# Cells moved out of the gelu stretches, other gaps in the norm chains, and the weight and bias of the expert tokens applied at their split

### What does this kernel compute?

```python
x = x + retention(layernorm(x))
x = x + ffn(layernorm(x))
x = x + scan(layernorm(x))
x = x + ffn(layernorm(x))

def ffn(x):
    h = x + attention(layer_norm(x, ln1_w, ln1_b), w_qkv, b_qkv, w_o, b_o)   # 16 heads of 8 channels, softmax
    return h + moe(layer_norm(h, ln2_w, ln2_b), w_gate, w1, b1, w2, b2)

def moe(t):                                     # 8 experts, 512 hidden, the top 2 for each token
    tw, ti = lax.top_k(softmax(t @ w_gate), 2)
    tw = tw / tw.sum(-1, keepdims=True)
    for e in range(8):
        we = jnp.where(ti == e, tw, 0.0).sum(-1)
        out = out + we[:, None] * (gelu(t @ w1[e] + b1[e]) @ w2[e] + b2[e])
    return out
```

### What was edited?

`outside` maps a place linearly from its quarter into the last 84% of the same quarter; the cells of retention, scan, front and routing go through it. The places of the front and routing cells, of the last weighted sum of values of each quarter, of the end of attention, of the rank and of the scatters get other numbers. The norm ahead of routing leaves `tn` without weight and bias: ScalarE applies them, per channel, as it copies the turned tokens, and VectorE applies them to `tn` in `g_split`, two passes over 128x512, once the turned tokens were copied.

```diff
--- before.py
+++ after.py
@@ -140,6 +140,11 @@
 BURST = 0.16
 
 
+def outside(cells):
+
+    return [(np.floor(4 * at) / 4 + (BURST + (1 - BURST) * (4 * at % 1)) / 4, cell) for at, cell in cells]
+
+
 def when_retention(n):
     first, span = n - 1.25, 0.76
     names = [("r_stats",), ("r_newton",), None, ("r_normal",), None, ("r_turn",), ("r_q",), ("r_k",), ("r_v",), ("r_kt",),
@@ -148,7 +153,7 @@
              ("r_spread", 2), ("r_pair", 4), ("r_sum", 1), ("r_pair", 5),
              ("r_spread", 3), ("r_pair", 6), ("r_sum", 2), ("r_pair", 7), ("r_sum", 3),
              ("r_gn", 0), None, ("r_gn", 1), ("r_gn", 2), None, ("r_gn", 3), None, ("r_out",)]
-    return [(first + span * i / len(names), (name[0], n, *name[1:])) for i, name in enumerate(names) if name]
+    return outside([(first + span * i / len(names), (name[0], n, *name[1:])) for i, name in enumerate(names) if name])
 
 
 def when_scan(n):
@@ -157,13 +162,14 @@
              ("s_rot", 0), ("s_rot", 1), ("s_scan", 0), None, ("s_scan", 1), ("s_back", 0), ("s_back", 1), ("s_phi",),
              ("s_turn", 0), None, ("s_turn", 1), ("s_stats", 0), ("s_stats", 1), ("s_newton",), None, ("s_scale",),
              ("s_norm", 0), ("s_norm", 1), ("s_norm", 2), ("s_norm", 3), ("s_out",)]
-    return [(first + span * i / len(names), (name[0], n, *name[1:])) for i, name in enumerate(names) if name]
+    return outside([(first + span * i / len(names), (name[0], n, *name[1:])) for i, name in enumerate(names) if name])
 
 
 def when_front(n):
-    out = [(n - 0.475, ("f_stats", n)), (n - 0.455, ("f_newton", n)), (n - 0.42, ("f_normal", n, 0)),
-           (n - 0.41, ("f_normal", n, 1)), (n - 0.39, ("f_turn", n)), (n - 0.365, ("f_q", n)), (n - 0.345, ("f_k", n)),
-           (n - 0.34, ("f_split_q", n)), (n - 0.315, ("f_v", n)), (n - 0.305, ("f_split_k", n))]
+    out = outside([(n - 0.48, ("f_stats", n)), (n - 0.46, ("f_newton", n)), (n - 0.41, ("f_normal", n, 0)),
+                   (n - 0.405, ("f_normal", n, 1)), (n - 0.38, ("f_turn", n)), (n - 0.355, ("f_q", n)),
+                   (n - 0.34, ("f_k", n)), (n - 0.33, ("f_split_q", n)), (n - 0.31, ("f_v", n)),
+                   (n - 0.295, ("f_split_k", n))])
     for t in range(NG):
         at = n + (t - 1) / 4
         out.append((at - 0.012, ("f_spread", n, t)))
@@ -182,17 +188,17 @@
             out.append((here, ("s", n, step, 0)))
             out.append((here + (1 - BURST) / TT / 8, ("s", n, step, 1)))
             if step:
-                out.append((here + (1 - BURST) / TT / 8 + 0.005, ("pv", n, step - 1)))
+                out.append((here + (0.005 if kt == TT - 1 else (1 - BURST) / TT / 8 + 0.005), ("pv", n, step - 1)))
             if kt == 1 and t:
                 out += [(here + 0.005, ("keep", n, t - 1)), (here + 0.035, ("turn_out", n, t - 1))]
-    return out + [(n + 1.01, ("pv", n, STEPS - 1)), (n + 1.022, ("keep", n, NG - 1)),
-                  (n + 1.034, ("turn_out", n, NG - 1)), (n + 1.05, ("ctx", n)), (n + 1.068, ("proj", n))]
+    return out + [(n + 1.041, ("pv", n, STEPS - 1)), (n + 1.052, ("keep", n, NG - 1)),
+                  (n + 1.064, ("turn_out", n, NG - 1)), (n + 1.085, ("ctx", n)), (n + 1.1, ("proj", n))]
 
 
 def when_routing(r):
-    names = (("g_stats", 0.085), ("g_newton", 0.105), ("g_normal", 0.14), ("g_turn", 0.17), ("g_logits", 0.195),
-             ("g_split", 0.205), ("g_pick", 0.22), ("g_weigh", 0.245))
-    return [(r + 1 + at, (name, r)) for name, at in names]
+    names = (("g_stats", 0.085), ("g_newton", 0.11), ("g_normal", 0.15), ("g_turn", 0.18), ("g_logits", 0.205),
+             ("g_split", 0.215), ("g_pick", 0.235), ("g_weigh", 0.255))
+    return outside([(r + 1 + at, (name, r)) for name, at in names])
 
 
 def burst(m, i):
@@ -202,8 +208,8 @@
 
 def when_experts(m):
     b = 2 * m + 1
-    out = [(b + 1.27, ("k_rank", m))]
-    out += [(b + 1.305 + 0.0175 * i, ("scatter", m, i)) for i in range(4 * TT)]
+    out = [(b + 1.305, ("k_rank", m))]
+    out += [(b + 1.335 + 0.0165 * i, ("scatter", m, i)) for i in range(4 * TT)]
     for s in range(TILES):
         if m == RUNS // 2 - 1:
             at = burst(m, 0) + 0.1 * s
@@ -273,7 +279,7 @@
         b_v = sb("b_v", [P, P])
         b_o = sb("b_o", [P, P])
         w_o = sb("w_o", [P, P])
-        ln_wb = sb("ln_wb", [P, 2])
+        ln_wb = sb("ln_wb", [P, 4])
         w_gate = sb("w_gate", [P, NE])
         w_psi = sb("w_psi", [P, 2 * P])
         w_sgate = sb("w_sgate", [P, P])
@@ -473,7 +479,7 @@
                 load(b_o[:], a["L0_ffn_b_o"].partition_broadcast(P))
                 load(b_phi[:], a["L0_attn_b_b_phi"].partition_broadcast(P))
                 load(w_o[:], a["L0_ffn_w_o"])
-                for i, n in enumerate(("ln1_w", "ln1_b")):
+                for i, n in enumerate(("ln1_w", "ln1_b", "ln2_w", "ln2_b")):
                     load(ln_wb[:, i:i + 1], a["L0_ffn_" + n].rearrange("(p o) -> p o", o=1))
                 load(ln2_w[:], a["L0_ffn_ln2_w"].partition_broadcast(P))
                 load(ln2_b[:], a["L0_ffn_ln2_b"].partition_broadcast(P))
@@ -884,7 +890,8 @@
                 act.copy(ctxT[:], filled("ctx", n)[:]).then_inc(act_freed, 1)
 
             def g_turn(r):
-                act.copy(tT, filled("g_turn", r)[:]).then_inc(act_freed, 1)
+                act.activation(tT, filled("g_turn", r)[:], ACT.Identity,
+                               bias=ln_wb[:, 3:4], scale=ln_wb[:, 2:3]).then_inc(act_freed, 1)
 
             def g_pick(r):
                 act.wait_ge(g_gap, r + 1)
@@ -1197,19 +1204,14 @@
                 if r:
                     dve.wait_ge(g_lo, r)
                 dve.wait_ge(g_root, r + 1)
-                for t in range(TT):
-                    last = dve.scalar_tensor_tensor(tn[:, t, :], z[:, r % 2, t, :], m_mv[:, t, 0:1], ln2_w[:],
-                                                    ALU.subtract, ALU.mult)
-                link(last)
-                for t in range(TT):
-                    last = dve.scalar_tensor_tensor(tn[:, t, :], tn[:, t, :], m_small[:, 2, t:t + 1], ln2_b[:],
-                                                    ALU.mult, ALU.add)
-                last.then_inc(g_normed, 1)
+                normal(tn, z[:, r % 2], m_mv, m_small[:, 2, :]).then_inc(g_normed, 1)
 
             def g_split(r):
                 if r >= 2:
                     dve.wait_ge(xs_done, 16 * 4 * TT * (r // 2))
-                dve.wait_ge(g_normed, r + 1)
+                dve.wait_ge(act_freed, act_ring.count("g_turn", r))
+                link(dve.tensor_tensor(tn[:], tn[:], ln2_w[:].unsqueeze(1).broadcast_to([P, TT, C]), ALU.mult))
+                link(dve.tensor_tensor(tn[:], tn[:], ln2_b[:].unsqueeze(1).broadcast_to([P, TT, C]), ALU.add))
                 dve.tensor_copy(parts[:, r % 2, :, 0, :], tn[:]).then_inc(g_hi, 1)
 
             def g_logits(r):
```

### What did one profiled run look like?

The page is one execution under the profiler, slowest core; times in us unless marked ns, Lnnn a source line. Parts: engine busy times, 40 slices in busy tenths (PEclk is TensorE's granted clock), DMA queues, the critical chain, the costliest instruction groups (busy, mean ns, idle before and its releaser), DMA issues. The chain is left out here.

```text
span 4021.5 us, 66841 instructions
## 1 busy us (share of the span) xinstructions
PE 3390.8 (84%) x25360; PEld 2185.8 (54%) x25360; DVE 2651.4 (66%) x5570; ACT 2553.2 (63%) x4979; POOL 1587.7 (39%) x1940
## 2 busy tenths in 40 slices
PE   3888999989888889898998989999898888888855
PEld 2444555656555456565555656655565555555544
DVE  4667567676677776767677676667767777777410
ACT  1445666666667676666766666676666666766733
POOL 1102225253363634426253442425344453635253
PEclk8788999989889899999999999999999989998877
DMA  6000223222223232323332232323223232322344
GB/s 215 1 1 14 95 78 120 78 96 87 87 98 99 97 103 94 106 80 105 95 111 89 96 101 84 117 79 113 88 95 101 82 110 87 112 92 94 114 142 149
DMA packets 219044, 382.67 MB, mean 95 GB/s; under 512 B 23784, under 2 KB 170600, under 8 KB 218600
## 3 DMA queue, kind: packets, MB, share of 16 engines
q0 software_dynamic: 55040, 255.34, 18.8%
q1 hardware_dynamic: 163688, 123.05, 10.2%
HBM read 297.05 MB, written 83.90 MB: 95 GB/s over the span
## 5 line engine op out<-in xcount | busy, mean ns | idle before, releaser
L1170 DVE TENSOR_REDUCE neg_max<-two 128x2 fp32r<-128x1024 f32 x1024 | 1245.5, 1223 | 643.9 <-PE two L698 636.1
L876 ACT ACTIVATE probs<-bank 128x512 f32<-128x512 f32 x2048 | 1115.3, 599 | 469.7 <-PE bank L718 466.2
L718 PE MATMUL bank<-Qs,Km 32*128 32x512 f32 x2048 | 620.7, 518 | 29.0 <-ACT probs L876 20.7
L801 PE MATMUL bank<-w_rows,hid 128*128 128x128 f32 x3840 | 574.5, 297 | 52.1 <-ACT hid L904 36.3
L730 PE MATMUL bank<-probs,val 128*32 128x512 f32 x4096 | 597.8, 658 | 5.1 <-ACT head_out L881 1.7
L801 PEld LDWEIGHTS bank<-w_rows,hid 128*128 128x128 f32 x3840 | 508.8, 205 | 156.0 <-ACT hid L904 55.6
L698 PE MATMUL two<-Km,Qs 32*128 32x512 f32 x2048 | 532.3, 517 | 70.6 <-DVE neg_max L1170 63.6
L904 ACT ACTIVATE hid<-bank,w_rows 128x256 f32<-128x256 f32 x960 | 385.5, 480 | 83.7 <-PE bank L791 76.1
L1418 POOL TENSOR_TENSOR y_sb<-y_sb,w_rows 128x256 f32<-128x256 f32 x240 | 179.2, 747 | 611.2 <-ACT y_sb L913 610.2
L698 PEld LDWEIGHTS two<-Km,Qs 32*128 32x128 f32 x2048 | 197.0, 190 | 394.1 <-DVE neg_max L1170 191.8
L1394 POOL DMA_INDIRECT xs<-parts,row_of x256 | 256.5, 1002 | 195.8 <-DVE w_row_of L1273 131.1
(11 more groups left out here) (261 smaller groups left out, 5906.1 us busy)
## 6 DMA issues: line engine op xcount, KB each, us to landing
xg<-xs SPq DMA_DIRECT2D x240, 256.0 KB
ys<-y_sb SPq DMA_DIRECT2D x240, 128.0 KB, 1.8
xs<-x SPq DMA_DIRECT2D x12, 640.0 KB, 16.6
x<-in_x SPq DMA_DIRECT2D x16, 256.0 KB, 3.6
xs<-parts,row_of POOLq DMA_INDIRECT x256, 2.4
y_g<-ys,row_of POOLq DMA_INDIRECT x256
out<-x SPq DMA_DIRECT2D x16, 256.0 KB, 2.5
w_rows<-all_w,w_row_of POOLq DMA_INDIRECT x240, 5.5
```

What stands on the lines that cost most here:

```text
L718: pe.matmul(for_act("s", n, step, g)[:], Km[rows, t % 2, P * kt:P * (kt + 1)], Qs[rows, t % 2, :], start=True, stop=True).then_inc(act_fil ...
L801: last = pe.matmul(dst[:, 0:P], hid[:, tile % 2, c, P * h:P * (h + 1)], w2, start=(c == 0), stop=(c == HC - 1))
L876: act.activation(probs[:, step % 2, g, :], filled("s", n, step, g)[:], ACT.Exp, scale=SCALE).then_inc(act_freed, 1)
L1170: dve.tensor_reduce(neg_max[:, t % 2, qt, cols], filled("max", n, t, qt, half)[:].rearrange("p (g k) -> p g k", g=2), AX_X, ALU.max, negat ...
```

### What were the times without the change?

| | |
|---|---|
| median of 3 runs | 4026.98 us (4025.26 to 4033.04) |
| profiled execution | 4023.36 us, span 4021.5 us |
| mean granted TensorE clock | 0.924 |
| TensorE (PE) busy | 3390.8 us (84%) |
| VectorE (DVE) busy | 2651.4 us (66%) |
| ScalarE (ACT) busy | 2553.2 us (63%) |
| GpSimd (POOL) busy | 1587.7 us (39%) |

### What was expected?

TensorE was taken to bound the kernel's middle (busy 3390.8 of 4021.5 us). 28 to 40 us back, 10 to 20 spent, so about 20 less, plus a little from ScalarE's shorter stretches: 4002 us, range 3960 to 4042.

### Did it help?

Run time went up by 1.7%.

The changed kernel took 4094.88 us (4090.11 to 4100.6 in four runs) against 4027.09 us before: ratio 1.0166, 95% interval 1.0149 to 1.0184, so 1.7% slower. The forecast was 4002 us.

A forecast was written before the change was run, and what follows sets the result against it.

The forecast's parts named there:

- context turn: TensorE's wait there, 29.8 us in 29 waits: gap grows from 0.016 to 0.021 of an image, 15 us back.
- routing turn: TensorE's wait there, 36.9 us in 20 waits: four second passes over the tokens leave the chain, 8 to 20 us back.
- front: TensorE's wait there, 57.5 us in 30 waits: gap from variance to turn 0.067 instead of 0.065, 5 us back.
- filler: Retention products TensorE did between second and third hidden product; without them its waits for gelu may grow 10 to 20 us.
- late start: Late start of the third gelu in the gelu stretch, which was to go away; no size given.
- the 0.2 of the sum: In the routing turn, the activation was to grow by about 0.2 us.
- The strongest way to slower: Work taken from the gelu stretches crowds VectorE outside them; TensorE's wait for row maxima, 63.6 us, doubles: about 4066 us.

### Why was the prediction wrong?

The forecast was 4002 us, and the changed kernel took 4094.9. The kernel before took 4027 to 4029 us in its three groups of runs. Each pass, the work of one image through one layer, is counted in quarters here, from one gelu stretch to the next; the gelu stretch is the part of a quarter in which ScalarE does gelus. A cell is one of the small named pieces of work that a pass is cut into, and its place on the scale sets its turn on its engine.

**The main cause: late ranks, 90 us.** The changed kernel takes 4094.9 us; with the places of routing weights, ranks and scatters put back, and all else as changed, it takes 4005.3 us. The same three places moved alone in the kernel before cost 59 us (4088.0 against 4029.2 us). The prediction looked at three chains (context turn, routing turn, front) by their waits in the trace before and left this fourth one out of the sum without a reason, although the diff moves it. Its wait before was 0.5 us, because the mask and shares were done 2.7 us ahead of the product that needs them. The routing weights were set from 0.245 to 0.255, which is a short step on the scale of places but crosses the beginning of a gelu stretch; the mapping then puts them behind it, at 0.294, behind the quarter's first row maximum on VectorE. TensorE's product of ranks waits 2.2 us for them in every even pass (32.7 us in 15 waits). In 11 of 14 even passes the granted clock fell to half within 2 us of that product; before, and with the three places put back, in none. The ranks end 7.2 us later in the quarter, so the 16 scatters, 1.0 us each and 1.3 us apart on GpSimd, reach further into the next quarter and stand ahead of the front's inverse root. By quarters, the even passes lose 55.9 us in their second and 28.6 us in their third quarter, and no other group of quarters loses more than 8 us. With the weights alone put back, 36 of the 90 us return (4059.2 us); the rest needs ranks and scatters back too, and which of these two costs more was not tried.

**The mapping was given the wrong sign.** The prediction said that TensorE, without filler in the gelu stretches, would wait 10 to 20 us more for gelu. The mapping alone, put into the kernel before, took 3961.0 us, 68 us less, and TensorE's waits for gelu were 50.6 and 34.2 us against 49.4 and 36.3. In the full change they are 75.5 and 30.9, so 20.7 us more in sum, but that is not the lost filler: the mapping alone adds none of it, and with weights, ranks and scatters put back they are 60.6 and 34.1. The sum priced what the cells did for the stretch and not what they cost it: in the trace before, ScalarE, with the gelus of the first two products done, had to copy a retention result (L845) and then wait for the third product:

```profile
2025.75 1.57 ACT L904 ACTIVATE hid<-bank,w_rows 128x256 f32<-128x256 f32 x4
2028.01 0.59 ACT L845 COPY arena<-bank 128x512 f32<-128x512 f32 x1 [0.70 <-PE bank L619]
2028.89 0.84 ACT L904 ACTIVATE hid<-bank,w_rows 128x256 f32<-128x256 f32 x2 [0.29 <-PE bank L791]
```

I had seen that late start and given it no number. Nor did the sum have the waits of the moved cells themselves: with the mapping alone, TensorE's wait of a scan product for row maxima falls from 42.0 to 8.1 us, that of the products that spread q and k for Exps from 30.8 to 2.2, and that for the front norm from 57.5 to 30.4, while the one for the routing norm grows from 36.9 to 89.1. In sum, TensorE is idle 28 us less and busy 36 us less. Nearly half of the gain, 31 us, falls into the first four of the 32 passes. Which of the moved cells brings how much was not tried.

**The end of attention: 15 us back were counted, 60 us were lost.** The step was that the context turn's wait, 29.8 us, halves as its gap grows from 0.016 to 0.021. The wait did fall, to 6.0 us, but the mapping alone had already brought it to 12.6. And the whole chain had been moved out of the gelu stretch as well: in the stretch the weighted sum was work that TensorE could do while ScalarE loaded its table and did gelus, and its copy fitted between two of them. Outside, the copy follows a table load of 1.28 us and two Exps, and TensorE waits for it, 29.2 us in 29 waits. With the mapping and these places the kernel takes 4021.0 us, with the mapping alone 3961.0. That these places cost 60 us is shown; the wait for the copy is the largest new entry, and how the rest arises stays open.

**The routing turn: 8 to 20 us back were counted, none came.** The step was that four operations leave the chain and that its gap, from statistics to turn, shrinks by only 0.005. With weight and bias moved to the split on top of the mapping alone, the kernel takes 3963.7 against 3961.0 us. The wait for the normed tokens does fall in that pair, from 89.1 to 65.1 us, as the step said (ScalarE's copy grew by 0.19 us, the 0.2 of the sum); a wait that goes from a list isn't time that goes from the kernel, as long as another wait behind it ends as late as before. In the full change it is longer than before (64.8 against 36.9 us): the mapping alone, which narrows this gap from 0.085 to 0.071, had raised it to 89.1, the split took 24 off, and the wider gaps of the full change (0.080) took off nothing more. Why they didn't stays open.

**The front** was expected to get 5 us back from a gap that hardly changes. TensorE's wait for it grew by 10.7 us, with 20.4 more in the even passes and 8.4 less in the odd ones, since GpSimd was busy with scatters, which the gap between two places doesn't show. With weights, ranks and scatters put back the wait was 46.1 us, 11 less than before.

**The strongest way to slower** was said to be crowding on VectorE, with the wait for the row maxima doubled. It fell, from 63.6 to 51.4 us. With the mapping alone it rose to 90.5 us and the kernel was the faster one by 68 us. So the forecast of 4066 us for that case comes near the measured 4095 by the wrong mechanism.

The account in medians: 4029 before, less 68 for the mapping, plus 60 for the end of attention, less 16 for the other gaps and the split, plus 90 for the late ranks, is 4095 us. It closes by itself, since each term is the difference of two neighbouring runs, and another order of steps would give other terms, as the 90 and 59 us for the late ranks show. The 16 is a remainder: the kernel with only the late ranks put back took 4005.3 us, and the one with the mapping and the end of attention 4021.0; the former's runs spread from 3994.9 to 4025.3, so little is built on it. The 90 us on top of the mapping and the 59 without it differ by the third quarter of the even passes, which is 36 us longer in sum in the first case and 5 us shorter in the second. There the mapping has moved the front's variance on VectorE later (with it alone 5.4 us behind the start of the quarter, 3.3 before), so it meets the late scatters: in the full change GpSimd's root begins 2.9 us behind the variance, before it was 1.4. With the late ranks alone the variance comes at 3.0 us and the root 1.5 us behind it.

### What carries over to other kernels?

Where positions on a scale set the order on several engines, price every moved cell by its consumer, also those whose wait is now near zero (0.5 us here): that says that the present place has slack, not that another will have it. Check a shift and a mapping together, as a step of 0.01 over an edge became one of 0.05 here. And take a change of many places apart before judging it: of this one, a part alone gained 68 us, and two others lost 60 and 90.

### What did the runs show of the hardware?

An idle stand of TensorE was mostly followed by half clock. In the pass shown it was busy for 2.30 of 4 us, was granted 0.58 over the next 4, and 24 and 32 products took 1.51 and 1.76 us instead of 0.86 and 1.06. The same wait of 2.2 us stood in 14 even passes; the clock fell within 2 us of its end in 11 of them and not in the other three. The fall made a quarter with retention products 1.5 us longer (31.9 against 30.3 us), and one with scan products at most 0.2 (24.8 to 25.0 against 24.8).

The clock records of these traces hold only full and half, so 0.58 is a mean of both. The Trainium skill (TensorE: Matmul & The Clock Gate, What's actually happening) has the same two levels for this clock gate, 2.4 and 1.2 GHz, and the trace agrees.

A table load of ScalarE cost 1.28 us and little more: in the timeline with the end of attention moved it starts at 1971.18, 0.01 us after the last gelu ends, and Exp starts at 1972.48, 0.02 us after its end. Neighbours without a load between them overlap by about 0.1 us (a copy from 1939.99 for 0.58 us, the next gelu from 1940.46), so the whole switch cost about 1.4 us by these rows. The Trainium skill (ScalarE: Activation LUTs, What ACT_TABLE_LOAD costs) has about 1283 ns for the load, which agrees, and about 1380 ns of drain for each switch, which these traces don't show; the measurement decides.
